# A two-layer network unrolled into one program whose stages of neighbouring batches are interleaved

## The chip, the cores and the metric

The kernel runs on one core of a Trainium2 chip. A core has TensorE (matrix products, with separate weight loads), VectorE, ScalarE, GpSimd, the queue engine SyncE, and 16 DMA engines that move data between HBM and the on-chip memory. The time is device microseconds of a whole run. Before the change the median of three runs is 5320.94 us (5320.6 to 5340.64). The execution that the profiler recorded took 5352.78 us itself; its trace spans 5350.7 us.

## The reference

`x` is float32 of shape (4, 256, 256, 256): batch, channel, rows, columns. Two layers follow each other.

```python
# layer 0, per batch
xp  = einsum('bchw,mc->bmhw', x, w_in)             # 256 channels -> 16
fs  = fftshift(fft2(xp, norm='ortho'))
enh = (abs(fs) + 1e-8) * gain * exp(1j*angle(fs))  # gain: 1 + 0.5 tanh(...) at high frequency, else 1
x1  = x + einsum('bmhw,cm->bchw', ifft2(ifftshift(enh), norm='ortho').real, w_out)
# layer 1, per batch
y    = (x1 - mean(x1)) * rsqrt(var(x1) + 1e-5) * gn_w + gn_b   # over channels and pixels
y    = mean over 2x2 pixels                        # 128 x 128
y, gate = split(einsum('oc,bchw->bohw', w_in, y))  # 2 x 128 channels
y    = silu(depthwise 3x3 convolution of y)
rows = forward and backward scan along each row;  cols = the same along each column
       # s = (1 - d) s + d v,  d = sigmoid(W_d y + b_d),  v = W_v y + b_v
y    = 0.5 * (rows + cols) * sigmoid(gate)         # rows, cols: each half the sum of its two scans
out  = x1 + resize(einsum('oc,bchw->bohw', w_out, y), 256 x 256, bilinear)
```

The two-dimensional Fourier transforms of the 16 projected channels are matrix products with cosine and sine tables.

## The kernel before, in words

Everything is float32 but two split bfloat16 factors. TensorE takes a float32 product as two passes, so a product of 512 columns shows as two instructions. The four batches go one after the other, and every batch goes through five stages. All engines meet in `leave()` at the end of each. Hardware loops (`Fori`) run over the batch and over most inner steps.

- **Projection** (DVE L967 to L981, PE L518 and L529, ACT L700 to L706). `x` comes in 64 pieces ("halves") of 1 MB, two row pairs of 256 pixels each, through a ring of 8 slots. For each half DVE adds rows and columns to 2x2 sums and sums them; ACT takes the sum of squares. For two halves PE projects to 32 rows (16 channels and 16 helper sums, four 32-column groups of the array, L518) and multiplies the pooled pixels by the layer 1 input weights (L529). DVE copies its two halves to the on-chip image `Y` (L978) and to the scratch `gate_d` (L981).
- **Fourier** (PE L548 to L575, DVE L1006 to L1063, ACT L717 to L744). All 16 channels forward, element-wise gain in groups of 4, all back. GpSimd splits the result into three bfloat16 parts (L844 to L847), stored as `xs_d`; the float32 result goes to `xe_d`.
- **Statistics** (PE L603, DVE L1075 to L1126). `xe_d` and the helper rows of `proj_d` are read back, seen as `m (g n) -> g m n` with g = 8, to complete mean and variance of `x1` without forming `x1`.
- **Layer**. A correction of `Y` by the pooled Fourier result (PE L612, DVE L1134), normalising (ACT L779), then 32 tiles of 4 rows: convolution with four taps on PE (L634) and five on DVE (L1164), SiLU, two scan products (L621, L622), gates (ACT L786 to L789), two scans on DVE (L1143, L1145), their sum on GpSimd (L865). Then the same by columns (L1180, L876, L881), and the gate half of the products (L612 again, L1192, L812, L1185, L886).
- **Output** (DVE L1211 to L1231, PE L668 and L669). Bilinear upsampling on DVE, the product with the output weights on PE (L668), the three bfloat16 parts against stacked weights (L669), and the addition to `x`, which is read again in halves of 1 MB and written from the same slot.

The order on every engine's queue is the order in which its block of code writes it. SP issues the loads and the `gate_d` stores in one fixed order and waits in it; ACT issues the stores of `proj_d` and of the output.

## Time and profile before

| | |
|---|---|
| median of 3 runs | 5320.94 us |
| the profiled execution itself | 5352.78 us |
| span of its trace | 5350.7 us |
| busy: PE, DVE, ACT, GpSimd | 75%, 72%, 32%, 15% of the span |
| moved | 1068.35 MB, 200 GB/s over the span |
| mean granted TensorE clock | 0.892 of full speed |
| setup before the first batch | 94 us |
| one batch (second: 1396 to 2715 us) | 1319 us |

In the second batch the stages stand, by start: projection 1396, Fourier 1662, statistics 1822, correction 1888, rows 1922, columns 2136, gates 2288, output 2388, end 2715. A matmul's recorded duration includes a tail that the next one overlaps, so starts tell the pitch and durations don't.

### The profile page before, as it was taken

The numbers are of one execution on the slowest core, as the hardware profiler recorded it, in microseconds if no ns is written. First come the engines' busy times: TensorE is split into PE (matmuls) and PEld (weight loads), VectorE is DVE, ScalarE is ACT, GpSimd is POOL, SyncE is SP. The second block draws the span as 40 slices with busy tenths as digits, with TensorE's granted clock in tenths as the row PEclk, the third lists the DMA queues.
The fourth block names the chain that finished last, engine by engine and source line by source line (L and its number), as shares of the span: only waits on it lengthen the run. The fifth ranks groups of instructions, "written<-read, shape, count | busy, mean of one in ns | idle before, by whom it ended". The sixth has DMA issues, their size and how long they took to land.

```text
span 5350.7 us, 53080 instructions
## 1 busy us (share of the span) xinstructions
PE 3986.6 (75%) x11732; PEld 1740.8 (33%) x11732; DVE 3876.5 (72%) x4784; ACT 1701.4 (32%) x2301; POOL 825.4 (15%) x612
## 2 busy tenths in 40 slices
PE   4786785788778587578877858758887785865887
PEld 2245231233225333123322633213332262321333
DVE  3555799877665579977766648997775664999776
ACT  3643334300354243420045414441005532444100
POOL 0004014300000411520000221251000022125100
PEclk9897897899899699789989979978998987997999
DMA  7853100599983400079998330008998823001999
GB/s 217 309 208 102 47 0 0 194 409 411 366 314 141 131 11 0 0 266 409 408 350 314 112 119 0 0 12 329 406 403 338 298 84 108 0 0 31 356 406 374
DMA packets 373489, 1068.35 MB, mean 200 GB/s; under 512 B 32422, under 2 KB 116358, under 8 KB 368254
## 3 DMA queue, kind: packets, MB, share of 16 engines
q1 hardware_dynamic: 286846, 765.04, 39.5%
q10 hardware_dynamic: 86528, 302.01, 14.0%
q8 instruction: 43, 0.70, 0.1%
q14 instruction: 72, 0.59, 0.0%
HBM read 685.25 MB, written 381.69 MB: 199 GB/s over the span
## 4 chain that ended last, share of the span: by engine, by line
DMA 35%; PE 25%; DVE 21%; issue 13%; SPq 2%; DVEq 2%; ACT 2%; POOL 1%; ACTq 0%; POOLq 0%
DMA gate_d<-SX 14%; DMA SX<-xs_d 12%; PE bank L668 10%; DVE SX L1145 7%; DMA SX<-proj_d 3%; DVE SX L1140 3%; DVE SX L1164 3%; PE bank L612 3%; PE bank L669 3%; PE bank L548 2%; DVE SX L1143 2%; PE bank L557 2%; DMA SX<-in_x 2%; DMA SX<-pe_d 1%; PE bank L634 1%
## 5 line engine op out<-in xcount | busy, mean ns | idle before, releaser
L668 PE MATMUL bank<-SX,wup 128*128 128x512 f32 x2048 | 1129.7, 634 | 259.2 <-DMA SX<-xs_d 220.3
L1231 DVE TENSOR_TENSOR SX<-SX,bank 128x1024 f32<-128x1024 f32 x512 | 618.7, 1219 | 387.9 <-PE bank L669 387.6
L668 PEld LDWEIGHTS bank<-SX,wup 128*128 128x128 f32 x2048 | 404.3, 202 | 700.4 <-issue 564.2
L621 PE MATMUL bank<-SX,wscan 128*128 (+1 forms) x512 | 337.5, 746 | 320.3 <-DVE SX L1140 285.4
L700 ACT ACTIVATE SX<-SX 128x2048 bf16<-128x2048 f32 x256 | 489.1, 1910 | 262.8 <-DMA SX<-in_x 227.1
L518 PE MATMUL bank<-SX,wproj 128*32 128x512 f32 x2048 | 311.3, 735 | 287.1 <-DMA SX<-in_x 230.5
L634 PE MATMUL bank<-Y,taps 128*128 (+1 forms) x1024 | 455.6, 597 | 86.0 <-DVE SX L1164 86.0
L529 PE MATMUL bank<-SX,wpool 128*128 128x512 f32 x1024 | 498.3, 632 | 0.0
L844 POOL TENSOR_TENSOR SX<-SX 128x512 f32<-128x512 f32 x64 | 82.2, 1285 | 2629.9 <-ACT SX L733 2629.9
L1143 DVE TENSOR_TENSOR_SCAN SX<-SX 128x516 f32<-128x516 f32 x256 | 432.2, 1688 | 31.2
L700 ACT ACT_TABLE_LOAD x32 | 41.1, 1283 | 1212.8 <-issue 1138.2
L669 PE MATMUL bank<-SX,wstack 96*128 96x512 bf16 x1024 | 407.3, 398 | 0.0
L1145 DVE TENSOR_TENSOR_SCAN SX<-SX 128x516 f32<-128x516 f32 x256 | 390.8, 1527 | 0.0
L786 ACT ACTIVATE SX<-bank,vec 128x512 f32<-128x512 f32 x256 | 175.7, 686 | 590.9 <-DVE SX L1145 442.0
L1164 DVE SCALAR_TENSOR_TENSOR SX<-Y,vec,SX 128x512 f32<-128x512 f32 x512 | 347.9, 747 | 0.0
L612 PE MATMUL bank<-SX,cmix 128*128 128x512 f32 x512 | 284.1, 670 | 84.3 <-DMA SX<-pe_d 60.8
L967 DVE TENSOR_TENSOR SX<-SX 128x1024 f32<-128x1024 f32 x256 | 311.9, 1218 | 23.0 <-issue 23.0
L622 PE MATMUL bank<-SX,wscan 128*128 (+1 forms) x512 | 320.2, 713 | 0.0
L529 PEld LDWEIGHTS bank<-SX,wpool 128*128 128x128 f32 x1024 | 196.8, 203 | 337.0 <-issue 336.1
L634 PEld LDWEIGHTS bank<-Y,taps 128*128 128x128 f32 x1024 | 189.1, 189 | 351.2 <-issue 351.2
L865 POOL TENSOR_TENSOR Y<-SX 128x512 f32 (+1 forms) x128 | 163.4, 1276 | 860.7 <-DVE SX L1145 860.7
L621 PEld LDWEIGHTS bank<-SX,wscan 128*128 128x128 f32 x512 | 93.7, 216 | 554.5 <-issue 553.4
(169 smaller groups left out, 5130.1 us busy)
## 6 DMA issues: line engine op xcount, KB each, us to landing
SX<-in_x SPq DMA_DIRECT2D x512, 1024.0 KB, 18.8
out<-SX ACTq DMA_DIRECT2D x256, 1024.0 KB, 10.0
proj_d<-SX ACTq DMA_DIRECT2D x128, 256.0 KB
gate_d<-SX SPq DMA_DIRECT2D x128, 256.0 KB, 15.7
SX<-gate_d SPq DMA_DIRECT2D x32, 1024.0 KB, 4.6
xs_d<-SX SPq DMA_DIRECT2D x192, 128.0 KB, 1.9
SX<-xs_d SPq DMA_DIRECT2D x128, 192.0 KB, 8.5
SX<-proj_d SPq DMA_DIRECT2D x64, 256.0 KB, 3.5
```

The lines of the kernel that those rows point to most:

```text
L529: last = mm(bank[:, 2 + 2 * o + q, :], wpool[:, h, o * P:(o + 1) * P], pooled[q][:, h, :], start=h == 0, stop=h == 1)
L612: mm(bank[:, 6 + n % 2, :], cmix[:, n // 4, half * P:(half + 1) * P], pe_t[:, (n % 4) * 512:(n % 4 + 1) * 512], start=True, stop=True).the ...
L621: mm(bank[:, 2 + q, :], wscan[:, 2 * w, :], rhs, start=True, stop=True)
L622: mm(bank[:, 4 + q, :], wscan[:, 2 * w + 1, :], rhs, start=True, stop=True).then_inc(s["z_ps"], 1)
L634: last = mm(bank[:, q, :], taps[:, k, :], rhs, start=k == 0, stop=k == len(TE_TAPS) - 1)
L668: mm(bank[:, 2 * k + j, :], wup[:, h * P:(h + 1) * P], up[q][:, px], start=True, stop=False)
L669: last = mm(bank[:, 2 * k + j, :], wstack[:, h * P:(h + 1) * P], stack[q][:, px], start=False, stop=True)
L700: A(junk, xslot[c].rearrange("p h n -> p (h n)"), ACT.Square, accum_out=sum_xx[:, bass.ds(8 * i + c, 1)]).then_inc(s["square_done"], 1)
L1143: v.tensor_tensor_scan(out=fsc[q][:, 0:SCAN], data0=keep[q][:, 0:SCAN], data1=take[q][:, 0:SCAN], initial=0.0, op0=ALU.mult, op1=ALU.add)
L1145: v.tensor_tensor_scan(out=bsc[q][:, 1:SCAN + 1][:, ::-1], data0=keep[q][:, 1:SCAN + 1][:, ::-1], data1=take[q][:, 1:SCAN + 1][:, ::-1], i ...
L1164: stt(conv[q].rearrange("p (r w) -> p r w", w=LOW), src, dw[:, tap:tap + 1], acc, ALU.mult, ALU.add)\
L1231: tt(xv, xv, bank[:, 2 * k:2 * k + 2, :].rearrange("p k n -> p (k n)"), ALU.add).then_inc(s["added"], 1)
```

## The change

The program has no hardware loop any more. Its order is written out: A(0) (projection of batch 0), B(0) (its Fourier stage), then for each batch b a stage D(b), statistics and layer, beside the projection of b+1, and a stage E(b), gating and output, beside the Fourier stage of b+1. D(3) and E(3) have nothing beside them. The meetings of all engines stand only between these ten stages. Further:

- D(b) is 8 steps of statistics, with 12 halves of the next batch's projection, and 71 steps of the layer with the other 52 halves: one in each of steps 0 to 31, 20 over steps 32 to 67. In a step each engine takes a different tile: normalising tile s, taps s-2, SiLU s-3, scan products and gates s-4, scans s-5; from step 36 the gate half of tile s-36.
- The projection doesn't multiply the pooled pixels. They are stored (`pool_d`, 1024 elements in each of 128 partitions for two halves) and read twice in D, for the two output halves. A product with `wpe` (bfloat16, 96 rows) adds the Fourier part, in place of the float32 correction; `ps_d` holds its six row groups, and is also read twice. The results leave PSUM through ACT (normalising or tanh).
- Five taps on PE, four on DVE. The sum of the two row scans goes to `sum_d`, the gates to `gate_d`, and GpSimd applies both in E. DVE merges all scans. In statistics a second product with `twice` replaces a DVE pass.
- E(b) is 64 steps, one half of 128 channels and 2048 pixels each. The output takes `xe_d` directly, as four products of 32 rows in the four row groups of the array, against `wxe`, in place of the three bfloat16 parts. `xe_c` is loaded by four DMAs, each seen in HBM as [2, 16, 512]. The next batch's Fourier stage is 76 pieces of a quarter transform, on two PSUM banks, gains in groups of 2 channels.
- The ring has 6 slots of 1 MB. SP writes out all loads in one order.

The core of the diff:

```diff
@@ constants and the order of stages
-YROWS = LOW + 3
+YROWS = LOW + 9
+SLOTS = 6
+ROWSTEPS, STEPS = 36, 71
+PIECES = 76
+TE_TAPS = [0, 1, 2, 3, 8]
+VE_TAPS = [4, 5, 6, 7]
+def stages(B):
+    order = [("A", 0, None), ("B", 0, None)]
+    for b in range(B):
+        nxt = b + 1 if b + 1 < B else None
+        order += DA_ORDER(b, nxt)
+        order += EB_ORDER(b, nxt)
+    return order
+def halves_in_stats(it):
+    return range(12 * it // 8, 12 * (it + 1) // 8)
+def halves_in_layer(s):
+    if s < 32:
+        return [12 + s]
+    return range(44 + 20 * (s - 32) // 36, 44 + 20 * (s - 31) // 36) if s < 68 else []
+def pieces_of(i):
+    return range(PIECES * i // 64, PIECES * (i + 1) // 64)
+def piece(k):
+    t, back = divmod(k, 2)
+    c = t // 2 - 3 * back
+    return ("fwd1 fwd2 inv1 inv2".split()[2 * back + t % 2], c) if 0 <= c < CM else (None, c)
...
@@ scratch in HBM
-        xs_d = scratch("xs_d", [B, 3, CM, PIX], BF16)
-        gate_d = scratch("gate_d", [B, P, LPIX])
-        pe_d = scratch("pe_d", [B, CM, LPIX])
...
+        pool_d = scratch("pool_d", [B, 32, P, 1024])
...
+        ps_d = scratch("ps_d", [B, 6, CM, LPIX], BF16)
+        sum_d = scratch("sum_d", [B, 32, P, 512])
+        gate_d = scratch("gate_d", [B, 32, P, 512])
...
@@ SyncE
+            def half_step(b, a):
+                p, e = divmod(a, 2)
+                if e == 0:
+                    load_upto(use_of["A", b, a] + SLOTS - 2)
+                else:
+                    sp.wait_ge(s["pool_done"], 64 * b + a + 1)
+                    sp.dma_start(pool_d[b, p], pooled[p % 2].rearrange("p h n -> p (h n)")).then_inc(s[f"pool_out{p % 2}"], 16)
+                    load_upto(use_of["A", b, a] + SLOTS - 2)
...
+                    def load_stats(it):
+                        if it >= 2:
+                            sp.wait_ge(s["st_done"], 8 * b + it - 1)
+                        for dst, src in ((xe_t[it % 2], xe_d[b]), (xq_t[it % 2], proj_d[b, CM:2 * CM])):
+                            sp.dma_start(dst, src.rearrange("m (g n) -> g m n", g=8)[:, :, it * 1024:(it + 1) * 1024])\
+                              .then_inc(s[f"st_in{it % 2}"], 16)
...
+                    def load_pooled(j):
+                        if j >= 2:
+                            sp.wait_ge(s["low_ps"], 64 * b + j - 1)
+                        sp.dma_start(pl[j % 2].rearrange("p h n -> p (h n)"), pool_d[b, j % 32]).then_inc(s[f"pl_in{j % 2}"], 16)
+                    def load_stack(g):
+                        if g >= 2:
+                            sp.wait_ge(s["low_ps"], 64 * b + 4 * g - 4)
+                        px = slice(g % 8 * 2048, (g % 8 + 1) * 2048)
+                        sp.dma_start(st[g % 2], ps_d[b, :, :, px].rearrange("i m n -> (i m) n")).then_inc(s[f"stk_in{g % 2}"], 16)
+                    def store_sum(j):
+                        sp.wait_ge(s["merged"], 64 * b + j + 1)
+                        sp.dma_start(sum_d[b, j], rst[j % 2]).then_inc(s[f"sum_out{j % 2}"], 16)
...
+                    for n, (sem, src) in enumerate((("part_a", 0), ("part_a", 0), ("part_a", 0), ("part_b", 1), ("part_b", 1), ("part_c", 2))):
+                        i = (0, 3, 5, 1, 4, 2)[n]
+                        sp.wait_ge(s[sem], b + 1)
+                        sp.dma_start(ps_d[b, i].rearrange("m (g n) -> g m n", g=8), part[src]).then_inc(s["ps_out"], 16)
+                    sp.wait_ge(s["ps_out"], 96 * (b + 1))
...
+                    def load_gating(p):
+                        if p >= 2:
+                            sp.wait_ge(s["y_fin"], 32 * b + p - 1)
+                        for dst, src in ((Rl, sum_d), (Gl, gate_d)):
+                            sp.dma_start(dst[p % 2], src[b, p]).then_inc(s[f"rg_in{p % 2}"], 16)
+                    def load_enhanced(g):
+                        if g >= 2:
+                            sp.wait_ge(s["up_ps"], 64 * b + 4 * g - 4)
+                        px = xe_d[b, :, g * 4096:(g + 1) * 4096].rearrange("m (j k n) -> k j m n", j=2, k=4)
+                        for r in range(4):
+                            sp.dma_start(xe_c[g % 2][32 * r:32 * r + 32, :], px[r]).then_inc(s[f"xe_in{g % 2}"], 16)
...
@@ TensorE
+                    def low(j, o, dst):
+                        for h in range(2):
+                            mm(dst, wpool[:, h, o * P:(o + 1) * P], pl[j % 2][:, h, :], start=h == 0, stop=False)
+                        px = slice(j % 4 * 512, j % 4 * 512 + 512)
+                        mm(dst, wpe[:, o * P:(o + 1) * P], st[j // 4 % 2][:, px], start=False, stop=True).then_inc(s["low_ps"], 1)
...
+                    for step in range(STEPS):
+                        if 0 <= step - 4 < 64:
+                            gates(step - 4)
+                        if 0 <= step - 2 < 32:
+                            i = step - 2
+                            pe.wait_ge(s["norm_done"], 32 * b + min(i + 2, 32))
+                            if i == 0:
+                                pe.wait_ge(s["pads_done"], b + 1)
+                            if i >= 2:
+                                pe.wait_ge(s["ve_conv"], (32 * b + i - 2) * len(VE_TAPS) + 1)
+                            for n, tap in enumerate(TE_TAPS):
+                                rhs = Y[:, 4 * i + 7 + tap // 3:4 * i + 11 + tap // 3, tap % 3:tap % 3 + LOW]
+                                last = mm(bank[:, i % 2, :], taps[:, n, :], rhs, start=n == 0, stop=n == len(TE_TAPS) - 1)
+                            last.then_inc(s["conv_ps"], 1)
+                        if step < 32:
+                            low_in(step)
+                            if step == 0:
+                                pe.wait_ge(s["stat_done"], b + 1)
+                            pe.wait_ge(s["norm_done"], 32 * b + step)
+                            low(step, 0, bank[:, 6, :])
+                        if 0 <= step - ROWSTEPS < 32:
+                            j = step - ROWSTEPS
+                            low_in(32 + j)
+                            if j < 2:
+                                pe.wait_ge(s["ve_conv"], (32 * b + 30 + j) * len(VE_TAPS) + 1)
+                            else:
+                                pe.wait_ge(s["gtanh_done"], 32 * b + j - 1)
+                            low(32 + j, 1, bank[:, j % 2, :])
+                        if other is not None:
+                            for a in halves_in_layer(step):
+                                project_after(a)
...
+                if kind == "E":
+                    for i in range(64):
+                        p, h = divmod(i, 2)
+                        n, u = 32 * b + p, 64 * b + i
+                        if other is not None:
+                            for m in pieces_of(i):
+                                fourier(other, m)
+                        pe.wait_ge(s["up_ready"], n + 1)
+                        pe.wait_ge(s[f"xe_in{p // 2 % 2}"], 64 * (8 * b + p // 4 + 1))
+                        pair = [(2 * u + e) % 3 for e in range(2)]
+                        for e in range(2):
+                            if 2 * u + e >= 3:
+                                pe.wait_ge(s["added"], 2 * u + e - 2)
+                            for m in range(2):
+                                a = e * 1024 + m * 512
+                                mm(bank[:, 2 * pair[e] + m, :], wup[:, h * P:(h + 1) * P], up[p % 2][:, a:a + 512], start=True, stop=False)
+                        for r in range(4):
+                            g32 = slice(32 * r, 32 * r + 32)
+                            last = mm(bank[:, 2 * pair[r // 2] + r % 2, :], wxe[g32, p % 2, h * P:(h + 1) * P], xe_c[p // 2 % 2][g32, :],
+                                      start=False, stop=True)
+                        last.then_inc(s["up_ps"], 1)
...
@@ ScalarE
+                    for step in range(STEPS):
+                        if 0 <= step - 4 < 64:
+                            gate(step - 4)
+                        if other is not None:
+                            for a in halves_in_layer(step):
+                                half_step(other, a)
+                        if 0 <= step - 3 < 32:
+                            i = step - 3
+                            act.wait_ge(s["ve_conv"], (32 * b + i + 1) * len(VE_TAPS))
+                            A(Y[:, 4 * i + 1:4 * i + 5, 1:1 + LOW], rows4(conv[i % 2]), ACT.Silu).then_inc(s["s_ready"], 1)
+                        if step < 32:
+                            act.wait_ge(s["low_ps"], 64 * b + step + 1)
+                            A(Y[:, 4 * step + 8:4 * step + 12, 1:1 + LOW], rows4(bank[:, 6, :]), ACT.Identity, scale=rs, bias=cshift[:, 0:1])\
+                                .then_inc(s["norm_done"], 1)
+                        if 0 <= step - ROWSTEPS < 32:
+                            j = step - ROWSTEPS
+                            q, n = j % 2, 32 * b + j
+                            act.wait_ge(s["low_ps"], 64 * b + 32 + j + 1)
+                            if j < 2:
+                                act.wait_ge(s[f"sum_out{q}"], 256 * (b + 1))
+                            else:
+                                act.wait_ge(s[f"gate_out{q}"], 16 * (n // 2))
+                            A(rst[q], bank[:, q, :], ACT.Tanh, scale=hrs, bias=hcs).then_inc(s["gtanh_done"], 1)
+                            act.wait_ge(s["gtanh_done"], n + 1)
+                            A(rst[q], rst[q], ACT.Identity, scale=0.5, bias=half).then_inc(s["g_st"], 1)
+                            act.wait_ge(s["g_st"], n + 1)
+                            act.dma_start(gate_d[b, j], rst[q]).then_inc(s[f"gate_out{q}"], 16)
...
+                if kind == "E":
+                    for i in range(64):
+                        if i:
+                            store_out(b, i - 1)
+                        if other is not None:
+                            for n in pieces_of(i):
+                                after_piece(other, n)
+                    store_out(b, 63)
...
@@ GpSimd
-                    g.tensor_tensor(rest[q], xe_s[r], parts[r][:, 0, :], ALU.subtract)
-                    g.tensor_tensor(parts[r][:, 1, :], xe_s[r], parts[r][:, 0, :], ALU.subtract).then_inc(s["pl_parts"], 1)
-                    pool.wait_ge(s["pl_parts"], b * 16 + c + 1)
-                    g.tensor_tensor(parts[r][:, 2, :], rest[q], parts[r][:, 1, :], ALU.subtract).then_inc(s["parts_done"], 1)
...
+                if kind == "E":
+                    for p in range(32):
+                        n = 32 * b + p
+                        yv4 = Y[:, 4 * p + 1:4 * p + 5, 1:1 + LOW]
+                        pool.wait_ge(s[f"rg_in{p % 2}"], 32 * (n // 2 + 1))
+                        gating.done(g.tensor_tensor(yv4, yv4, rows4(Rl[p % 2]), ALU.add))
+                        gating.wait()
+                        gating.done(g.tensor_tensor(yv4, yv4, rows4(Gl[p % 2]), ALU.mult))
+                        gating.wait()
+                        edge = g.tensor_copy(Y[:, 4 * p + 1:4 * p + 5, 0:LW:LW - 1], Y[:, 4 * p + 1:4 * p + 5, 1:1 + LOW:LOW - 1])
+                        if p in (0, 31):
+                            gating.done(edge)
+                            gating.wait()
+                            edge = g.tensor_copy(Y[:, 129 * (p // 31), :], Y[:, 1 + 127 * (p // 31), :])
+                        edge.then_inc(s["y_fin"], 1)
...
@@ VectorE
-                    v.tensor_copy(Y[:, bass.ds(16 * i + 4 * p + 2, 4), 1:1 + LOW],
-                                  bank[:, 2 + q, :].rearrange("p (r w) -> p r w", w=LOW)).then_inc(s["y_ev"], 1)
-                    dve.wait_ge(s[f"gate_out{q}"], 16 * (b * 16 + 2 * i + p // 2) + 16)
-                    v.tensor_copy(gstage[q], bank[:, 4 + q, :]).then_inc(s["g_st"], 1)
...
+                    for step in range(STEPS):
+                        i, n = step - 3, step - 5
+                        conv_on, scan_on = 0 <= i < 32, 0 <= n < 64
+                        todo = list(halves_in_layer(step)) if other is not None else []
+                        if conv_on:
+                            conv_tap(i, 0)
+                        if scan_on:
+                            take_in(n)
+                        if conv_on:
+                            conv_tap(i, 1)
+                        for a in todo[:1]:
+                            pool_rows(other, a)
+                        if conv_on:
+                            conv_tap(i, 2)
+                        for a in todo[:1]:
+                            pool_cols(other, a)
+                        if conv_on:
+                            conv_tap(i, 3)
+                        if 0 <= n - 1 < 64:
+                            merge(n - 1)
+                        if scan_on:
+                            scan(n, False)
+                            scan(n, True)
...
+                    rows_up(0)
+                    cols_up(0)
+                    rows_up(1)
+                    for i in range(64):
+                        p, h = divmod(i, 2)
+                        u = 64 * b + i
+                        if h == 0 and p + 1 < 32:
+                            cols_up(p + 1)
+                        if h == 1 and p + 2 < 32:
+                            rows_up(p + 2)
+                        xs = x_ready(dve, "E", b, i)
+                        dve.wait_ge(s["up_ps"], u + 1)
+                        for e in range(2):
+                            pair, xv = (2 * u + e) % 3, xs[:, e * 1024:(e + 1) * 1024]
+                            tt(xv, xv, bank[:, 2 * pair:2 * pair + 2, :].rearrange("p k n -> p (k n)"), ALU.add).then_inc(s["added"], 1)
+                        if other is not None:
+                            for m in pieces_of(i):
+                                around_piece(other, m)
...
```

## Rows read from the trace of the kernel before

**Rows 1.** The page, part 1: busy time, share of the span, instructions.
```profile
PE 3986.6 (75%) x11732; PEld 1740.8 (33%) x11732; DVE 3876.5 (72%) x4784; ACT 1701.4 (32%) x2301; POOL 825.4 (15%) x612
```

**Rows 2.** Busy time by stretch: setup, then the eight stretches of the second batch.
```profile
core 0: us, PE busy (x) PEld busy (x) DVE busy (x) ACT busy (x) POOL busy (x), PEclk, DMA share, GB/s
0.00:94.00 94.00, 31.63 (x844) 29.29 (x844) 12.11 (x33) 16.78 (x25) 0.20 (x4) 1.00 0.58 139
1396.00:1662.00 266.00, 200.65 (x768) 67.46 (x768) 160.44 (x257) 156.25 (x168) 0.00 (x0) 0.90 0.81 307
1662.00:1822.00 160.00, 123.37 (x512) 105.25 (x512) 94.14 (x157) 59.36 (x109) 63.73 (x48) 0.86 0.29 92
1822.00:1888.00 66.00, 27.81 (x34) 8.89 (x34) 29.38 (x65) 1.49 (x2) 0.00 (x0) 0.58 0.46 140
1888.00:1922.00 34.00, 33.37 (x65) 10.41 (x66) 21.33 (x31) 24.43 (x30) 0.98 (x8) 0.96 0.04 15
1922.00:2136.00 214.00, 170.63 (x380) 69.78 (x379) 202.37 (x248) 83.50 (x125) 35.74 (x28) 0.99 0.00 0
2136.00:2288.00 152.00, 93.96 (x135) 30.09 (x133) 147.50 (x114) 66.73 (x99) 79.38 (x48) 0.77 0.00 0
2288.00:2388.00 100.00, 74.39 (x160) 26.52 (x160) 78.75 (x97) 29.34 (x36) 26.66 (x21) 0.86 0.81 274
2388.00:2715.00 327.00, 267.27 (x672) 110.65 (x672) 231.26 (x221) 0.00 (x0) 0.00 (x0) 0.94 1.02 406
```

**Rows 3.** DMA in the whole span, and issues by line: KB each, median us to landing.
```profile
DMA packets 373489, 1068.35 MB, mean 200 GB/s; under 512 B 32422, under 2 KB 116358, under 8 KB 368254
...
SX<-in_x SPq DMA_DIRECT2D x512, 1024.0 KB, 18.8
out<-SX ACTq DMA_DIRECT2D x256, 1024.0 KB, 10.0
proj_d<-SX ACTq DMA_DIRECT2D x128, 256.0 KB
gate_d<-SX SPq DMA_DIRECT2D x128, 256.0 KB, 15.7
```

**Rows 4.** A stretch in which only the loads of the statistics run.
```profile
1864.00:1876.00 12.00, 6.58 (x9) 1.84 (x8) 6.63 (x12) 0.00 (x0) 0.00 (x0) 0.73 0.47 190
```

**Rows 5.** PE in order of time: start, us, line, instructions in the run.
```profile
2113.83 7.13 PE L634 MATMUL bank<-Y,taps 128*128 x16 [1.62 <-DVE SX L1164]
...
1652.27 1.92 PE L518 MATMUL bank<-SX,wproj 128*32 128x512 f32 x16 [0.39 <-DMA SX<-in_x]
...
1803.20 1.89 PE L575 MATMUL bank<-inv,SX 128*128 128x256 f32 x8
...
1390.67 1.02 PE L668 MATMUL bank<-SX,wup 128*128 128x512 f32 x2
...
1391.74 1.02 PE L668 MATMUL bank<-SX,wup 128*128 128x512 f32 x2
```

**Rows 6.** DVE in order of time; the last row is of the column stretch.
```profile
2114.24 5.45 DVE L1164 SCALAR_TENSOR_TENSOR SX<-Y,vec,SX 128x512 f32<-128x512 f32 x8
...
1648.40 1.22 DVE L967 TENSOR_TENSOR SX<-SX 128x1024 f32<-128x1024 f32 x1
...
2120.47 1.23 DVE L1143 TENSOR_TENSOR_SCAN SX<-SX 128x516 f32<-128x516 f32 x1
2121.62 1.21 DVE L1145 TENSOR_TENSOR_SCAN SX<-SX 128x516 f32<-128x516 f32 x1
...
2267.56 2.50 DVE L1145 TENSOR_TENSOR_SCAN SX<-SX 128x516 f32<-128x516 f32 x1
```

**Rows 7.** ACT in order of time: first and last pass of one gate, a square.
```profile
2109.42 0.69 ACT L786 ACTIVATE SX<-bank,vec 128x512 f32<-128x512 f32 x1 [2.47 <-DVE SX L1145]
...
2110.77 0.71 ACT L789 ACTIVATE SX<-SX,cols 128x512 f32<-128x512 f32 x1
...
111.88 1.91 ACT L700 ACTIVATE SX<-SX 128x2048 bf16<-128x2048 f32 x1 [1.03 <-issue]
```

1527 lines of the change are left out of this document (667 added, 860 removed).

## The prediction, made before the changed kernel ran

> **What bounds the kernel now.** I read the page's busy times first: no engine is busy for more than 75% of the span [rows 1]. Then the busy time by stretch [rows 2], where each stretch of a batch shows its own limit. In the output stretch the DMA share is 1.02 at 406 GB/s, so the 16 DMA engines are full, 25.4 GB/s each. Rows (1922 to 2136) belong to VectorE, busy 202 of 214 us, and columns too, 147.5 of 152. In projection nothing is full: DMA share 0.81, PE 200 of 266 us, DVE 160. The DMA issues [rows 3] give the reason. Per pair of halves 2.10 MB of x, 0.26 MB of `gate_d` and 0.26 MB of `proj_d` move, 2.62 MB, which is 6.5 us at 406 GB/s, but a pair takes 266/32 = 8.3 us. The store of `proj_d` is seen in HBM as k m n with k = 4. If only 4 DMA engines carry it, each of these has 2.36/16 + 0.262/4 = 0.213 MB, which is 8.4 us at 25.4 GB/s. A second case supports this: the loads of the statistics, with g = 8 outermost, show a share of 0.47 at 190 GB/s when alone [rows 4], that is 8 engines at 24 GB/s. So I take it that a transfer runs on as many engines as its outermost extent in HBM allows, and that the fullest engine sets the pace.
>
> The Trainium skill states it so: DMA: Bandwidth & Descriptors, section "Why a DMA increments its semaphore by 16 and not by 1", takes the largest k up to 16 that divides the slowest dimensions of both sides. The trace agrees for extents 4 and 8.
>
> **The change part by part.** A batch now costs D + E instead of 1319 us, plus A(0) and B(0) ahead, and the last D and E are alone.
>
> *Prices* [rows 5 to 7]. PE: a float32 pass of 512 columns 0.43 us (16 in 7.13), so a product 0.86; a bfloat16 pass 1.07 - 0.86 = 0.21 (the next pair of L668 starts 1.07 us later); a quarter transform 1.72 (8 passes of half the width, 1.89 with its tail); the projection of a pair 1.72, 0.86 a half. DVE: tap 0.68, pass of 1024 1.14 to 1.22, scan 1.15, pass of 512 0.62 to 0.70. ACT: a gate 2.06 (three passes), a square 2.1 with its accumulator, a pass 0.6 to 0.8, and 1.03 lost behind each store that ACT issues.
>
> *A(0)*. The stores grow by `pool_d`: per pair 2.10 + 0.52 MB over 16 engines and 0.26 over 4 is 0.229 MB on the fullest, 9.0 us, times 32 = 289; the first six slots load during the setup (-15), ends cost 10: 285 us. DVE (122), PE (55) and ACT (some 180) lie beside it.
>
> *B(0)*. Two consecutive pieces use one PSUM bank, so PE waits for ACT's copy (0.6 and two hops, 0.9 in all, an estimate) twice in four pieces: 4 x 1.72 + 1.8 = 8.7 us, 19 times, 165. ACT stands still for DVE twice in each of 8 groups, about 2.5 us each, 40. With the ends 215 us, against 160 before. Groups of two channels keep DVE's small operations and halve its large ones, some 95 us in all (94 before, with GpSimd's splitting beside it), so DVE is not the bound.
>
> *D(b), statistics.* 8.4 MB on 8 engines is 1.05 MB each; 12 halves add 0.115 MB each on the first four (x and `pool_d` over 16, `proj_d` over 4). 2.43 MB at 25.4 GB/s = 96 us, and double buffering with SP waiting in order for DVE brings it to 105. Then the norm: before, 6 us from the last cross sum to the normalising; now four passes of 2048 elements and six stores of 0.52 MB on 8 engines (15 us) and the first load lie in it: 24 us.
>
> *D(b), rows.* PE per step: scan products 1.72, five taps 4.30, `low` 1.93, projection 0.86 = 8.8 us. DVE: four taps 2.72, take 0.68, scans 2.30, merge 0.62, pooling 1.14 + 0.70 = 8.2. ACT: gate 2.06, square 2.1, SiLU 0.63, normalise 0.81, share of store 0.8 = 6.4. DMA: x 65.5, pooled store 16.4, projection 32.8, pooled load 32.8, stack 6, sums 16.4 = 170 kB on the fullest engine, 6.7 us. PE sets it; with DVE close behind I take 9.1, for 28 steps 255, filling 22, four steps of 6.6 = 26.
>
> *D(b), columns.* ACT per step: gate 2.06, 0.56 halves 1.2, share of store 0.45, tanh 0.81, halving 0.7, its store 1.03 = 6.25; DVE 4.9, PE 4.2. ACT becomes the bound, 6.35 x 32 = 203, and 12 to drain. The columns were 4.75 us a tile, and this step also does the gate half. D = 105 + 24 + 303 + 215 + 3 = 650 us. The stretch from 1822 to 2388 with the projection ahead was 832.
>
> *E(b)*. Per step: x and out 2.10 MB, gates and sums 0.26, Fourier traffic 0.13 over 16 engines, and 0.066 MB of `xe_c` whose HBM view has 2 outermost, so I put it on 2 engines. The fullest has 12.06 MB in E, 475 us; spread evenly it would be 163.6/406 = 403. PE: upsampled product 3.44, the four row groups 0.86 if they run together, as the four column groups of L518 do, 1.2 pieces 2.05 = 6.4, with switches 6.75, 432 us. The trace has no row groups: one after another they would be 3.44, so 0.86 to 3.44; I take 0.86, the nearest row being L518. DVE: additions 2.3, upsampling 1.8, gain 1.5 = 5.6; GpSimd's two passes on `Y` are beside it. Where GpSimd ran for half of the columns, a scan took 2.50 instead of 1.21 us [rows 2, 6], so DVE may lose a us a step, up to 6.8. Three engines within 15% of each other, and a ring of 6: I take 7.65 us a step, 490 us. Before, output and Fourier were 487.
>
> The skill has a rule against this: the same page, section "Specifications", gives some 358 GB/s of HBM for a core. By it E would take 457 us and A 258. The output stretch ran at 406 [rows 2], so the trace differs and the measurement decides; both lie below my terms.
>
> *D(3)*: statistics 55, norm 24, filling 20, 28 steps at PE's 8.0 (227), 20, columns 32 at ACT's 4.45 (142), 12 = 500. *E(3)*: 11.5 MB on the fullest engine less the preload, 445 us, against 327 for the output alone; the gates that were 100 us of their own are now GpSimd's, beside it.
>
> *Moved queues.* SP carries everything but three kinds of stores. In a step of D it waits for PE (`low_ps`), DVE (`merged`, `pool_done`), and behind these waits stand the x loads; they are four halves ahead, some 36 us, and hide a landing of 18.8 [rows 3]. If that cover goes, DVE and ACT stall.
>
> *Sum.* Setup 94 [rows 2], A 285, B 215, three D 1950, three E 1470, D(3) 500, E(3) 445: 4959, with 2 us around the span 4961 against the profiled 5352.8. The median was 0.6% below that execution, so 4930 us.
>
> **The rivals.** *1, evenly loaded engines.* If a transfer with a small outermost extent doesn't crowd few engines, A is 235, statistics 75 (D 620), E bound by PE at 445, E(3) 370, D(3) 480, B 215: 94 + 235 + 215 + 1860 + 1335 + 480 + 370 + 2 = 4591, 4560 as a median. For it: the projection could also have waited on the landing of `gate_d`, 15.7 us for two pairs [rows 3]. Against it: rows 4.
>
> *2, row groups one after another.* PE in E is 3.44 + 3.44 + 2.05 = 8.9 a step, 588 us; E(3) is 455. 4961 + 294 + 10 = 5265, 5240 as a median. For it: no row shows such products. Against it: L518.
>
> *3, slower.* The ring in E. A slot's round is load (18.8), use, ACT's issue one step later, store (10.0) and SP's turn [rows 3]. Before, 8 slots at 5.1 us gave a round of 41; six slots at 7.65 allow 46. SP and ACT now also stand in waits of the Fourier pieces between the turns, and each wait that lasts a step lengthens the round. At 60 us a step takes 10: E 640, E(3) 640: 4961 + 450 + 195 = 5606, 5570. It ends above the present time from a step of 9.2 us, a round of 55. For it: the landings of rows 3; against it: these contain queueing, which shrinks as fewer loads are in flight.
>
> **How the numbers follow.** My case 0.50, rival 1 0.18, rival 2 0.13, rival 3 0.19 (0.01 of it ends within 0.5%, with 0.02 from the others' ends). A measurement can't tell less than 0.5% from no change. That gives faster 0.79, same 0.03, slower 0.18. My case's own range is 4780 to 5100; with most of the rivals 4520 to 5400.
>
> **What would show it.** The stretches of the new trace: A 285 with a share near 0.75 to 0.85; statistics 105 with a low share while waits end at loads; rows at 9.1 us with PE over 90% busy; columns with ACT over 90% busy; E 490 with waits of DVE and PE ending at x and `xe_d` loads, and the four row-group products starting 0.1 us apart. Starts 0.4 us apart are rival 2; E near 430 and A near 235 are rival 1; E over 590 with x loads last is rival 3. I am wrong in the whole if in D engines wait in turn, so that a step costs PE's time plus DVE's.

## The result, and the profile after

The changed kernel takes 5916.98 us (median of four runs, 5903.0 to 5920.6) against 5320.77 for the kernel before in the same series: a ratio of 1.111, 95% interval 1.107 to 1.114. It is 11% slower. The forecast was 4930, faster, with a range up to 5400; it missed in sign and in range.

The page of the changed kernel, its busy times and its issues to landing:

```profile
PE 4035.0 (68%) x12884; PEld 1720.3 (29%) x12884; DVE 3247.9 (55%) x4760; ACT 1675.1 (28%) x2310; POOL 340.3 (6%) x428
...
DMA packets 361454, 1308.75 MB, mean 221 GB/s; under 512 B 36646, under 2 KB 71462, under 8 KB 295710
...
ring<-in_x SPq DMA_DIRECT2D x512, 1024.0 KB, 7.0
out<-ring ACTq DMA_DIRECT2D x256, 1024.0 KB, 4.3
```

Against [rows 1] PE's share has fallen from 75 to 68% and DVE's from 72 to 55%: the programs were to run beside each other, and yet every engine stands more. Against [rows 3] a load of x lands in 7.0 us instead of 18.8 and a store in 4.3 instead of 10.0, with 22% more bytes to move in all. So transfers queue less than before, and the memory is not what is late.

Busy time by stretch of the changed kernel. The rows are setup, A(0), B(0), the three parts of D(0) (statistics with norm, rows, columns; the border at 974 lies some 20 us ahead of the last row tile's convolution, which starts at 994.88), and then E(0), D(1), E(1), D(2), E(2), D(3), E(3):

```profile
core 0: us, PE busy (x) PEld busy (x) DVE busy (x) ACT busy (x) POOL busy (x), PEclk, DMA share, GB/s
0.00:107.00 107.00, 31.62 (x844) 29.30 (x844) 13.99 (x40) 7.81 (x18) 0.20 (x4) 1.00 0.55 153
107.00:390.00 283.00, 112.94 (x512) 21.59 (x512) 117.56 (x193) 147.06 (x160) 0.00 (x0) 0.62 0.86 316
390.00:563.00 173.00, 124.44 (x512) 98.27 (x512) 78.91 (x288) 54.06 (x91) 0.21 (x4) 0.92 0.18 54
563.00:712.00 149.00, 56.41 (x164) 20.44 (x165) 52.04 (x105) 31.71 (x35) 0.86 (x4) 0.67 0.70 207
712.00:974.00 262.00, 260.17 (x786) 105.29 (x785) 216.09 (x299) 157.83 (x213) 0.00 (x0) 0.99 0.78 260
974.00:1198.00 224.00, 193.20 (x528) 68.00 (x526) 195.97 (x232) 171.68 (x237) 0.00 (x0) 0.96 0.80 279
1198.00:1943.00 745.00, 477.31 (x1536) 226.07 (x1536) 341.06 (x544) 52.11 (x89) 83.96 (x98) 0.82 0.61 217
1943.00:2583.00 640.00, 512.37 (x1474) 193.83 (x1474) 463.87 (x636) 362.88 (x484) 1.07 (x8) 0.90 0.77 255
2583.00:3331.00 748.00, 473.58 (x1536) 227.46 (x1536) 340.62 (x544) 52.11 (x89) 83.98 (x98) 0.81 0.61 215
3331.00:3960.00 629.00, 509.08 (x1474) 193.84 (x1474) 459.69 (x633) 360.18 (x480) 1.07 (x8) 0.91 0.77 256
3960.00:4706.00 746.00, 473.25 (x1536) 226.78 (x1536) 344.60 (x549) 55.01 (x94) 83.95 (x98) 0.81 0.62 218
4706.00:5222.00 516.00, 435.13 (x962) 180.62 (x962) 357.81 (x444) 222.64 (x324) 1.07 (x8) 0.92 0.45 140
5222.00:5914.00 692.00, 375.46 (x1024) 128.83 (x1024) 265.73 (x258) 0.00 (x0) 83.94 (x98) 0.74 0.61 217
```

Measured beside forecast: setup 107 (94), A(0) 283 (285), B(0) 173 (215), D 635, 640 and 629 (650), D(3) 516 (500), but E 745, 748 and 746 (490), and E(3) 692 (445). The four output stages are (745 + 748 + 746 + 692) - (3 x 490 + 445) = 1016 us over. The other stages together are 61 under, which makes up the difference between the span of 5914 and the 4959 of the sum. So one question is left: what makes a step of E 11.6 us, when PE is busy 7.5 of it, DVE 5.3 and the DMA engines 0.61 of the time? The output stretch of before had a share of 1.02 [rows 2].

The chain of waits says it. It is taken in E(3) of the changed kernel, where no Fourier piece runs; the columns are start, length in us, and what:

```profile
5623.58 0.57 SPq L502
5624.16 0.04 issue
5624.20 0.44 SPq L495
5624.68 7.23 DMA Z<-gate_d
5631.91 0.07 issue
5631.98 1.18 POOL Y L884
5633.16 0.07 issue
5633.23 1.19 POOL Y L886
...
5635.32 0.69 DVE Z L1197
5636.01 2.27 DVE ring L1222 x2
5638.31 3.88 DMA out<-ring
5642.21 0.33 SPq L377
5642.54 0.04 issue
5642.58 0.43 SPq L495
5643.02 0.04 issue
5643.06 7.48 DMA Z<-gate_d
```

Follow it as a ring. SP issues a gating load (L495); it lands after 7.2 us; GpSimd (POOL) applies it to `Y` (L884, L886); DVE makes the upsampled rows from `Y` (L1197, `rows_up`), which in DVE's order stands ahead of the additions of the same step; the additions (L1222) let ACT store a slot; when the store has landed, SP may load x into the slot (L377), and behind that wait in SP's order stands the next gating load (L495). One turn is one tile, which is two steps of E, 5643.06 - 5624.68 = 18.4 us here. The turn before it, 5598.58 to 5624.68, took 26.1, as it ran through PE's products and the four loads of `load_enhanced` (SPq L502, 0.6 us each, behind a wait for PE). The stage's mean is 692/32 = 21.6.

The waits of the same stage (5260 to 5900), first the engines' and then SP's queue, show the same ring in bulk (total us, times, longest):

```profile
POOL Y L884 <- DMA Z<-gate_d: 548.2, 28, 29.1
DVE Z L1196 <- POOL Y L888: 326.5, 27, 17.9
...
PE bank L706 <- DVE ring L1222: 287.6, 28, 16.3
```

```profile
SPq L377 <- DMA out<-ring: 478.6, 47, 18.7
SPq L502 <- PE bank L709: 60.7, 14, 5.2
```

GpSimd is busy 84 us in this stage, so its 548 us of waiting would cost nothing, if DVE did not wait for it (326.5) and SP, which has to issue what GpSimd waits for, did not stand 478.6 us for stored slots.

### The profile page after: what moved, and what is told of

It reads as the page before. It is cut to its first block, busy times and chain, and to the rows that moved or that the text cites. A ratio compares the mean times of both kernels' runs of the same rounds, so it can differ in the third digit from the quotient of the medians.

```text
span 5914.0 us, 40018 instructions
## 1 busy us (share of the span) xinstructions
PE 4035.0 (68%) x12884; PEld 1720.3 (29%) x12884; DVE 3247.9 (55%) x4760; ACT 1675.1 (28%) x2310; POOL 340.3 (6%) x428
## 4 chain that ended last, share of the span: by engine, by line
PE 40%; DMA 25%; DVE 8%; issue 6%; ACT 5%; POOL 5%; SPq 4%; ACTq 1%; DVEq 0%; POOLq 0%
DMA Z<-gate_d 13%; PE bank L672 9%; PE bank L706 9%; PE bank L637 5%; DMA Y<-proj_d 5%; DMA out<-ring 3%; DVE ring L1222 3%; PE bank L709 3%; PE bank L655 3%; PE bank L658 3%; SPq L502 3%; POOL Y L886 2%; POOL Y L884 2%; PE bank L564 2%; PE bank L604 1%
## 5 line engine op out<-in xcount | busy, mean ns | idle before, releaser
L706 PE MATMUL bank<-Z,wup 128*128 128x512 f32 x2048 | 1123.5, 689 | 928.4 <-DVE ring L1222 910.2
L706 PEld LDWEIGHTS bank<-Z,wup 128*128 128x128 f32 x2048 | 422.9, 216 | 1474.5 <-DVE ring L1222 1015.8
L1222 DVE TENSOR_TENSOR ring<-ring,bank 128x1024 f32<-128x1024 f32 x512 | 601.2, 1216 | 229.3 <-PE bank L709 229.0
L637 PE MATMUL bank<-Z,wpool 128*128 128x512 f32 x1024 | 507.2, 619 | 164.3 <-DMA Z<-ps_d 114.6
L672 PE MATMUL bank<-Y,taps 128*128 128x512 f32 x1280 | 570.9, 592 | 4.3 <-ACT Y L833 4.3
L728 ACT ACTIVATE Z<-ring 128x2048 bf16<-128x2048 f32 x256 | 488.1, 1907 | 210.0 <-ACT Z L735 80.0
L962 DVE TENSOR_TENSOR Z<-ring 128x1024 f32<-128x1024 f32 x256 | 312.2, 1220 | 159.7 <-DMA ring<-in_x 158.6
L884 POOL TENSOR_TENSOR Y<-Y,Z 128x512 f32<-128x512 f32 x128 | 150.7, 1178 | 4296.4 <-DMA Z<-gate_d 4296.4
L709 PE MATMUL bank<-Z,wxe 32*128 32x512 f32 x2048 | 331.8, 721 | 0.0
L637 PEld LDWEIGHTS bank<-Z,wpool 128*128 128x128 f32 x1024 | 196.2, 195 | 463.3 <-issue 383.9
L655 PE MATMUL bank<-Y,wscan 128*128 128x512 f32 x512 | 309.1, 686 | 16.0 <-ACT Y L830 16.0
L1149 DVE TENSOR_TENSOR_SCAN Z<-Z 128x516 f32<-128x516 f32 x256 | 311.9, 1218 | 0.0
L1142 DVE TENSOR_TENSOR_SCAN Z<-Z 128x516 f32<-128x516 f32 x256 | 309.2, 1208 | 0.0
L658 PE MATMUL bank<-Y,wscan 128*128 128x512 f32 x512 | 299.2, 666 | 1.6 <-DVE Z L1137 1.4
```

Source lines behind the costliest of these rows:

```text
L637: mm(dst, wpool[:, h, o * P:(o + 1) * P], pl[j % 2][:, h, :], start=h == 0, stop=False)
L655: mm(bank[:, 2 + q, :], wscan[:, 2 * col, :], rhs, start=True, stop=True).then_inc(s["z_ps"], 1)
L658: mm(bank[:, 4 + q, :], wscan[:, 2 * col + 1, :], rhs, start=True, stop=True).then_inc(s["v_ps"], 1)
L672: last = mm(bank[:, i % 2, :], taps[:, n, :], rhs, start=n == 0, stop=n == len(TE_TAPS) - 1)
L706: mm(bank[:, 2 * pair[e] + m, :], wup[:, h * P:(h + 1) * P], up[p % 2][:, a:a + 512], start=True, stop=False)
L709: last = mm(bank[:, 2 * pair[r // 2] + r % 2, :], wxe[g32, p % 2, h * P:(h + 1) * P], xe_c[p // 2 % 2][g32, :], start=False, stop=True)
```

## The experiments

Theory L is this loop. The main rival R is that the ring of six slots, or the traffic, sets the step. A second question is older than the result: whether few-engine DMAs crowd single engines (theory F), on which the forecast built A(0), the statistics and E. All times are medians of four runs. The kernel before measured 5338, 5336 and 5331 us in the three series (medians of seven).

**e1_skew.** The gating loads stand two tiles earlier in SP's order; nothing else.

```
+                    load_gating(2)
+                    load_gating(3)
...
-                        if h == 0 and p + 2 < 32:
-                            load_gating(p + 2)
+                        if h == 0 and p + 4 < 32:
+                            load_gating(p + 4)
```

> Changed kernel, with one edit: in the output stages SP issues the loads of the gating tile (row sums and gates) two tiles earlier in its order, four ahead instead of two. The waits on these loads and their number stay the same, no tile is added. Theory L (a loop through SP's in-order queue: a gating load stands behind the wait for a stored slot, VectorE's next rows_up stands behind that load, its additions behind rows_up, and the stored slot behind the additions; 21.6 us for a tile of two steps): the loop is broken, the output stages fall to what bounds them next, the three beside Fourier pieces from 746 to 490 us each and the last one from 692 to 445, and the kernel to about 5917 - 3 x 256 - 247 = 4900 us (4800 to 5100). Rival R (the ring of six slots, or the traffic itself, sets the step, and the place of the gating loads does not matter): all four stages stay within 3% and the kernel stays above 5750.

Measured: 4936.28 us, 0.924 of before (0.922 to 0.927). Busy time by stretch of E(0), E(1) and E(3) in this kernel, with the columns of before:

```profile
1196.00:1697.00 501.00, 431.42 (x1536) 216.52 (x1536) 361.55 (x546) 53.22 (x91) 97.10 (x98) 0.94 0.88 327
...
2338.00:2844.00 506.00, 433.59 (x1536) 218.26 (x1536) 359.42 (x546) 54.35 (x92) 94.58 (x102) 0.93 0.88 325
...
4488.00:4943.00 455.00, 344.75 (x1024) 122.04 (x1024) 271.88 (x258) 0.00 (x0) 96.77 (x98) 0.86 0.85 330
```

Four stages give back 244, 242, 241 and 237 us, with the same instructions, the same six slots and the same bytes. R falls. GpSimd's wait for the gates is still long, here within 400 us of E(1), but DVE hardly waits for GpSimd any more: an engine's waiting alone says nothing of its cost.

```profile
POOL Y L886 <- DMA Z<-gate_d: 327.4, 26, 29.1
...
DVE Z L1198 <- POOL Y L890: 16.0, 4, 6.4
```

The edit lengthens the loop by two tiles; it doesn't remove it. In E(3) of this kernel, where the DMA share is 0.85, a chain of waits still runs through a gating load that lands after 22.1 us (4692.80), and DVE waits 104.1 us for GpSimd within 350 us. What holds that stage is the question of e4.

**e2_depth.** SP asks for one half less of prefetch in E.

```
-                        load_upto(use_of["E", b, i] + SLOTS - 2)
+                        load_upto(use_of["E", b, i] + SLOTS - 3)
```

> Changed kernel, with one edit: in the output stages SP asks for one half less of prefetch, so that at step u it waits for the store of half u-3 instead of u-2; the ring has the same six slots. Theory L: the wait for the stored slot that stands ahead of the gating loads is over one step earlier, so one way round the loop opens by a step; the way by the xe loads and TensorE stays, so that only part comes back: output stages 550 to 700 us instead of 746, kernel 5100 to 5700. Rival R (ring depth sets the step): one slot less of prefetch makes each stage longer, kernel above 5917.

Measured: 5614.2 us. E(0) is 699 us and E(3) 556. Both lie in the range that L gave. Less prefetch made it faster by 303 us. This is the sharpest blow to R, as a stage held by the depth of its ring can't gain from a shallower one. SP's wait for stored slots in E(3) fell from 478.6 us (within 640) to 290.1 (within 460), and its wait for the enhanced channels' turn (L502 behind PE) rose from 60.7 to 82.9: the way round by PE is still closed, as L had it.

**e3_poolq.** GpSimd issues the gating loads from its own queue, still two tiles ahead.

```
-                        if h == 0 and p + 2 < 32:
-                            load_gating(p + 2)
...
                         edge.then_inc(s["y_fin"], 1)
+                        if p + 2 < 32:
+                            load_gating(p + 2)
```

> Changed kernel, with one edit: in the output stages the gating tile's loads are issued by GpSimd, which uses the tile, from its own queue right after it has finished the tile before, and no longer by SP. Theory L: the loop through SP is open whichever queue takes the loads, so the stages fall as with the earlier loads on SP, to 490 and 445 us, kernel 4800 to 5100. If it is instead the distance in tiles that matters and not the queue, this kernel (still two tiles ahead) stays above 5750 while the one with loads four tiles ahead falls. Rival R: unchanged within 3%.

Measured: 4955.57 us; E(0) 507, E(3) 470. With the distance in tiles unchanged the loss is gone, so what counts is that the load stands behind SP's wait for a slot. In e1 the greater distance helps as it moves the load ahead of the waits for two further tiles.

**e6_skew_proj4.** e1 with the projection's store as four DMAs.

```
-act.dma_start(proj_d[b, :, ...].rearrange("m (k n) -> k m n", k=4), pstage[q])
+for r in range(4):
+    act.dma_start(proj_d[b, :, ... + r * 512 ...], pstage[q][32 * r:32 * r + 32, :])
```

> The kernel with the gating loads two tiles earlier, and besides the projection's store of 128 rows x 512, which went out as one DMA whose outermost extent is 4, goes out as four DMAs of 32 rows each. Theory F (a DMA is carried by as many engines as its outermost extent on the memory side allows, so the projection's store crowds four engines, and these set the first stage's 283 us): the first stage falls to 227 to 255 us, and the kernel by the same 30 to 55 us against the one with the earlier gating loads alone. Rival G (the engines are evenly loaded, and the first stage is held by the total rate or by the ring): the first stage stays within 5 us of 283, or grows by the three further issues per pair on ACT.

Measured: 4868.27 us, 68 below e1. A(0) of e1, then of this kernel:

```profile
104.00:389.00 285.00, 113.01 (x512) 21.57 (x512) 117.48 (x192) 147.06 (x160) 0.00 (x0) 0.61 0.85 311
```

```profile
102.00:323.00 221.00, 113.97 (x512) 21.68 (x504) 116.98 (x192) 142.70 (x160) 0.00 (x0) 0.58 1.00 398
```

The same bytes in 221 instead of 285 us, and the mean share of the 16 engines goes from 0.85 to 1.00. F holds here. Both gains, 64 us in the stage and 68 in the kernel, are over the top of what was expected (the stage at 227, the kernel 55 us).

**e4_skew_xe16.** e1 with the enhanced channels' loads in an order whose outermost extent is 16.

```
-...rearrange("m (j k n) -> k j m n", j=2, k=4)
+...rearrange("m (j k n) -> k m j n", j=2, k=4)
```

> The kernel with the gating loads two tiles earlier (its profile: output stages of 501 to 508 us beside Fourier pieces at 327 GB/s and TensorE busy 434, the last one 455 us at 330 GB/s and TensorE busy 345), and besides the 32 x 4096 loads of the enhanced channels are laid out so that their outermost extent on the memory side is 16 and no longer 2; the rows of the small weight wxe are permuted to match. Theory F (a DMA is carried by as many engines as its outermost extent allows, and the fullest engine sets the output stages): they fall to what TensorE or the total rate of about 400 GB/s allows, 440 to 480 us each and the last one 380 to 420, the kernel from 4936 to 4750 to 4850. Rival G (TensorE and the waits between the engines set these stages): less than 5 us per stage, kernel within 20 us of 4936.

Measured: 4840.39 us. In this kernel E(0), E(1) and E(3):

```profile
1196.00:1697.00 501.00, 430.84 (x1540) 216.88 (x1536) 370.84 (x552) 58.00 (x97) 97.11 (x98) 0.94 0.89 330
...
2329.00:2822.00 493.00, 429.19 (x1540) 216.70 (x1536) 368.11 (x554) 58.39 (x98) 99.30 (x98) 0.94 0.91 336
...
4448.00:4843.00 395.00, 326.60 (x1028) 116.37 (x1026) 274.94 (x262) 2.68 (x4) 87.68 (x98) 0.92 0.96 381
```

It splits the question: E(3), without Fourier pieces, falls by 60 us to near the bytes' own time (381 GB/s), as F says. The three with Fourier pieces give 0, 13 and 10 us, where F expected at least 21 and G under 5: nearer to G, and not far from the difference between kernels that share a stage (E(0) was 501 us in e1 and 496 in e6, whose edit isn't in it). The kernel's total, 96 us less, is within F's range, but not by F's stages; some 17 us of it lie in the D stages (641, 633 and 506 us in e1; 632, 628 and 503 here), which this edit doesn't touch, and stay unexplained.

**e5_skew_st16.** e1 with the statistics' loads and the pooled sums' stores as m g n instead of g m n.

```
-...dma_start(dst, src.rearrange("m (g n) -> g m n", g=8)[:, :, ...])
+...dma_start(dst, src.rearrange("m (g n) -> m g n", g=8)[:, :, ...])
```

> The kernel with the gating loads two tiles earlier, and besides the loads of the statistics and the six stores of the pooled sums have an outermost extent of 16 instead of 8 (the rows of the tile are channel-major instead of group-major, and the constant matrices that sum over groups are permuted to match). The stretch from the start of a layer stage to its first row step took 147 us and moved 31 MB at 209 GB/s. Theory F: with all engines it falls to 105 to 125 us, kernel from 4936 to 4800 to 4850. Rival G (the stretch is held by the chain load, gram products, VectorE's two passes, and then by the chain of small operations of the normalization): unchanged within 5 us per stretch, kernel within 20 us of 4936.

Measured: 4743.04 us, 193 below e1, where 85 to 135 was expected. In the first layer stage the stretch took 102 us at 301 GB/s instead of 147 at 209, which is 45 us of the 48 that the whole gives per batch. The columns took 211 us instead of 222 and the output stage 506 instead of 501. No reason for the 11 us is known, and the layout isn't shown to be one: e7_all has it too, and its columns take 226.

**e7_all.** The four edits together; its diff is those of e1, e6, e4 and e5.

> All four edits together: gating loads two tiles earlier, the projection's store as four DMAs, the enhanced channels' loads with outermost extent 16, the statistics' loads and the pooled sums' stores with 16. Theory F: the gains add, as they lie in different stages: 4868 (with the first two) less 3 x 35 and 50 for the output stages less 4 x 30 for the statistics, about 4590 (4500 to 4780). Rival G on both: within 30 us of 4868.

Measured: 4613.35 us, 0.865 of before (0.862 to 0.869). The gains of the single edits beyond e1 are 68, 96 and 193, in sum 357; together they gave 323. So they add to within a tenth. It is inside F's range (4500 to 4780).

**e8_before_proj4.** The kernel before with its projection store as four DMAs, by the same lines as in e6.

> The kernel before, with one edit: the projection's store of 128 rows x 512 goes out as four DMAs of 32 rows instead of one with an outermost extent of 4. Its projection stretch took 266 us, four times. Theory F: the four engines that carried the store were the fullest there as well; the stretch falls to 222 to 240 us, and the kernel from 5338 to 5160 to 5230. Rival G: unchanged within 20 us, or slower by the three further issues per pair on ACT.

Measured: 5280.93 us, 0.989 (0.985 to 0.993), 55 us less, where at least 106 was expected. The store's crowding was a cost there too, but a smaller one than I put. Two projection stretches of before, up to the last pair, then one of this kernel, which reaches 14 us beyond the start of its last pair's projection:

```profile
103.00:348.00 245.00, 187.62 (x732) 61.80 (x724) 150.91 (x241) 151.31 (x163) 0.00 (x0) 0.90 0.82 310
1408.00:1654.00 246.00, 189.30 (x736) 63.37 (x728) 151.04 (x241) 151.73 (x163) 0.00 (x0) 0.91 0.81 308
```

```profile
105.00:338.00 233.00, 182.52 (x736) 61.22 (x735) 153.28 (x249) 148.24 (x163) 0.00 (x0) 0.95 0.91 327
```

These windows aren't alike, so starts are the better measure. PE's projection products (L518) run from 98.5 to 347.6 us before, 7.8 a pair, and from 99.0 to 323.7 here, 7.0 a pair. The first product of the Fourier stage (L548) starts at 361.1 before and at 346.5 here. So the pairs gain 24 us, of which 9 are lost behind the last pair: 15 us per batch, and four times that is about the measured difference. The next bound is ACT. The chain of waits from 150 to 310 us names no engine but ACT, and 24.7% of it are the issues of this store, four of which take 2.1 us together (209.00 to 211.08). With two squares at 2.1 and a copy at 0.6 that is 6.9 us of ACT per pair, by which the 7.0 are explained. F was the bound, with ACT's 0.8 us a pair below it.

**e9_evict_first.** e7_all, with ACT's eviction of a Fourier piece ahead of its wait for the store.

```
+                        if other is not None:
+                            for n in pieces_of(i):
+                                after_piece(other, n)
                         if i:
                             store_out(b, i - 1)
```

> The kernel with all four edits (4613 us; output stages beside Fourier pieces of 497 us, DMA share 0.90, TensorE busy 431, its waits behind ACT's evictions of the Fourier pieces, which stood 265 of 440 us in ACT's queue behind the issue of the store, that waits for VectorE's additions), and besides ACT evicts the Fourier piece of a step before it issues the store of the half before. Theory P (TensorE's 65 us of standing per stage come from these evictions): stages of 450 to 475 us, kernel 4510 to 4560. Rival (they come from VectorE's elementwise block at every eighth piece, and in other steps an eviction held up is in time anyway): within 20 us of 4613; and if the later store costs prefetch in the ring, slower.

Measured: 4574.88 us, 0.858 of before (0.855 to 0.860), 38 below e7_all, between the two expectations, so that neither holds as it was put. Two E stages of this kernel:

```profile
1084.00:1571.00 487.00, 435.96 (x1561) 218.46 (x1559) 372.40 (x558) 61.87 (x102) 95.43 (x98) 0.95 0.90 340
2158.00:2642.00 484.00, 428.61 (x1555) 215.30 (x1553) 365.62 (x557) 61.50 (x101) 96.30 (x98) 0.95 0.90 341
```

In e7_all the four kinds of evictions waited 265 us in all for additions within 440 us; they now wait for PE instead. The three stages give 10, 13 and 9 us. PE still stands 51 to 55 us in each, and what holds it there isn't settled: DVE's block for two channels at every eighth piece lies in the chain (2407 to 2422 in e7_all, with 6.7 us of standing behind it), but it was not tried alone. This is the fastest kernel of the study.

**e10_layouts_loop.** The three layouts of DMAs, but the gating loads back where the changed kernel had them: e7_all with the diff of e1 taken back.

> The kernel with all four edits without the first: the three layouts of DMAs are kept, the gating loads stand again where the changed kernel had them. Theory L (the loop's length is latencies of waits, loads that land in 7 us and store that land in 4 us on engines that are 0.62 busy, so that emptier engines shorten it little): output stages of 700 to 745 us, the last one 640 to 690, kernel 5500 to 5620. Rival Q (the loop costs much only as the loads and stores queue on crowded engines): output stages under 600, kernel under 5150.

Measured: 5424.22 us, 811 above e7_all. E(0) is 684 us, E(3) 630:

```profile
1087.00:1771.00 684.00, 473.68 (x1536) 227.24 (x1536) 344.09 (x549) 55.97 (x94) 82.25 (x98) 0.84 0.67 241
4790.00:5420.00 630.00, 367.84 (x1025) 127.53 (x1024) 270.55 (x261) 1.58 (x3) 84.59 (x98) 0.76 0.66 239
```

L expected 700 to 745, 640 to 690 and a kernel of 5500 or more, and all three came out lower. Q expected under 600 and under 5150, and falls. So the loop costs much on evenly loaded engines too, but L had its length too fixed. Against e7_all the loop costs 187 us in E(0), where it cost 244 on the crowded engines, and 239 in E(3), where it cost 237. Some 57 us in a stage with Fourier pieces went with the crowding. The loads of the loop do land sooner: in E(0) the median of the `gate_d` loads is 4.1 us instead of 7.0 and that of the enhanced channels' 2.7 instead of 6.7, with `sum_d` at 3.9 in both. Over 32 turns the first alone would be 93 us at most, so it is enough for the difference; that it is the cause isn't shown.

## Why the prediction was wrong, point by point

**The step that failed** is the price of E, 7.65 us a step (6.95 in E(3)); measured were 11.6 and 10.8. It was made from the busy times of the engines and the bytes of the fullest DMA engine, as if all of them could be kept at work; the order within SP's queue was priced in D only ("Moved queues"), where its waits hide behind four halves of prefetch. In E the prefetch is no cover, since SP's wait for a stored slot is ahead of a load that the additions themselves need, two engines on. Going through the instructions that stand behind `load_upto` in E would have shown `load_gating`, whose consumer is GpSimd, whose `y_fin` DVE awaits ahead of the additions that free the slot. Its length could not be had exactly beforehand. GpSimd's two passes, DVE's rows and two additions are 5.3 us in the new trace; with the landings of [rows 3], 10.0 for a store and 18.8 for a load, one turn would be some 34 us, an estimate, and with the new ones, 3.9 and 7.2, it is 18.4. Either is more than the two steps of 7.65, 15.3 us, that a turn had.

**Rival 3** was right in the sign, in the place (E and E(3)) and in saying that SP's waits lengthen the round, and its 5570 was the nearest of the four numbers. Its mechanism was not: it blamed the depth of the ring and landings of 18.8 and 10.0 us [rows 3]. The landings fell to 7.0 and 4.3, and with one half less in flight the kernel got faster (e2_depth). Its chance of 0.19 was too small for a kernel in which one queue in order carries almost all loads.

**Rival 1** (evenly loaded engines) falls in A(0), the statistics and E(3): e6, e5 and e4 each moved their own stage by 64, 45 and 60 us. **Rival 2** falls: in the trace of the changed kernel the four products of the row groups, eight passes (L709 x8), take 1.14 us together in most steps (5620.49, granted clock 1.00), and up to 2.09 where PE had just stood (1.87 at 5615.06, clock 0.59). One after another they would be 3.44; the column groups of L518 ran together in the same way [rows 5].

**The other terms.** A(0) took 283 for 285 and D(0) 635 for 650. In the rows, 28 steps went by in 251.3 us (735.73 to 987.03, starts of L655), 8.98 each for 9.1, with PE busy throughout, as forecast. In the columns, 31 steps took 171.6 us (1013.20 to 1184.76, first products of L637), 5.53 each and not 6.35. The window of 974 to 1198 has PE busy 193 of 224 us, DVE 196 and ACT 172, so the bound named there, ACT over 90% busy, was wrong, and its price too high. Rows and columns together came to 486 for 518. Statistics took 116 for 105, as the first loads land 18.5 us after the stage begins and one issued later takes 26.8 beside the x loads; the norm took 33 for 24, with 21.0 for the last store of the pooled sums. So D's 635 is near by terms that partly cancel. In D(3), 28 steps at 8.0 are 224 and not the 227 that the sum has, which changes nothing. B(0) took 173 for 215: I added 40 us of ACT's standing to PE's 165, but PE's pieces and DVE's block alternate in a period of 17.7 us per two channels (442.47, 460.17 are the same line of DVE two channels apart), 8 x 17.7 = 142, and ACT's standing lies within that.

**E without the loop.** e1_skew came to 4936 against the 4930 forecast, which is luck in part, and its E stages to 501 to 506 for 490. The fullest engine, by which I named that bound, holds E(3) (455 for 445) but not the other three: they hardly moved when it was relieved (e4). Their price was near by a second limit of like size, which e4 and e9 point to and don't isolate: PE's 431 us of work and its standing between the three engines, which the forecast had at 432. And the agreement of the total has compensating terms in it, B(0) 42 and the first three D 9 to 17 under each, E 10 to 16 over each.

**Few engines, and the rate of one core.** e6 spread the projection's store and the stage's rate rose from 311 to 398 GB/s; e5 did so for extents of 8, from 209 to 301, and e4 for extents of 2 in E(3), from 330 to 381. The Trainium skill (DMA: Bandwidth & Descriptors, section "Why a DMA increments its semaphore by 16 and not by 1") has the number of engines as the largest k up to 16 that divides the slowest dimension of both sides. The rates of these three runs agree with it for 2, 4 and 8 against 16. The same page of the Trainium skill, section "Specifications", puts the HBM limit of a core at some 358 GB/s. This core, running alone, exceeded it in A(0) of e6_skew_proj4 (398) and in E(3) of e4_skew_xe16 (381), and the measurement decides.

## What to carry to other kernels

When stages are merged, list for every load what stands ahead of it in its issuing queue, and follow that wait back through all engines: if it leads to work which this load feeds, there is a loop, its latencies add up, and busy times don't show it. The cheapest cure is to move the load ahead in its queue by a turn or two of the loop, or to let its consumer's queue issue it; here four lines were worth 980 us. And look at the outermost extent of every DMA in a stage whose DMA share stays below 1 while everyone waits for DMA.

## What was not expected of the hardware

One store of 256 KB per pair, beside 2.62 MB of other transfers, held the whole first stage: issued as four, the mean share of the DMA engines went from 0.85 to 1.00 and 64 of 285 us were gone. In the kernel before, four such issues cost ACT 2.1 us a pair, and ACT became the bound there.

I had feared that GpSimd's passes slow DVE in E by up to a microsecond a step, as beside the column scans [rows 6]. In E(0) of the changed kernel DVE was busy 341 us, 5.3 us a step, below the 5.6 that I had for it alone. But there the loop lets the two engines work in turn. Without it both take longer over the same work: in E(0) DVE is busy 361.6 us in e1_skew and 369.1 in e7_all, and GpSimd 97.1 and 94.8 instead of 84.0. A pass for the upsampled rows (L1202 in e7_all) takes 0.69 us as a rule, and 1.67 in five cases that ran during a GpSimd pass on `Y` (as at 1195.58); GpSimd's passes take 1.5 us and more there instead of 1.18. The additions out of PSUM stay at a mean of 1.216 us in all three kernels. So there is a loss where the passes meet, 0.3 to 0.4 us in the mean of a step and not a whole one.

The loop costs TensorE twice: with the waits of the changed kernel, E(3) ran at a mean granted clock of 0.74 (1.00 is the upper level, 2.4 GHz) and PE was busy 375 us with its 1024 instructions; in e4_skew_xe16, where it waits less, the clock was 0.92 and the same work took 327 us.
